# Loads of the third stage moved into the second, and the first rows of the last stage made in the third

**Profiler page.** How to read it: one execution, slowest core, us unless ns; L and a number is a source line. 1 busy time by engine, 2 the same in 40 slices (tenths; PEclk the granted TensorE clock), 3 DMA queues, 4 the chain that set the end, 5 groups by cost and what they waited for, 6 DMA issues and landing times. The chain is left out here.

```text
span 4480.5 us, 59518 instructions
## 1 busy us (share of the span) xinstructions
PE 4262.9 (95%) x21688; PEld 3456.6 (77%) x21688; DVE 2214.4 (49%) x5596; ACT 1532.2 (34%) x3172; POOL 446.0 (10%) x495
## 2 busy tenths in 40 slices
PE   6999998999999999999999998899999997999999
PEld 4767765778888888888888886577777776888887
DVE  3444463786666666666666662334444333222222
ACT  4555553242221212121221211444444442333322
POOL 8888600000000000000000000000000000000000
PEclk7999999999999999999999999899999998999999
DMA  7575735766464545545454555200110005001000
GB/s 212 153 203 141 228 122 220 252 229 234 155 206 152 202 171 194 183 155 209 152 204 145 199 179 169 97 15 29 33 46 29 20 20 216 28 28 56 28 28 38
DMA packets 189372, 602.50 MB, mean 134 GB/s; under 512 B 27960, under 2 KB 40456, under 8 KB 161084
## 3 DMA queue, kind: packets, MB, share of 16 engines
q1 hardware_dynamic: 175164, 548.75, 35.4%
q0 software_dynamic: 13952, 50.34, 4.9%
HBM read 488.85 MB, written 109.20 MB: 133 GB/s over the span
## 5 line engine op out<-in xcount | busy, mean ns | idle before, releaser
L173 PE MATMUL ff_acc<-ff_w_s,ff_hid_s 128*128 128x512 f32 x3072 | 755.3, 395 | 0.0
L173 PEld LDWEIGHTS ff_acc<-ff_w_s,ff_hid_s 128*128 128x128 f32 x3072 | 569.1, 189 | 118.7
L173 PE MATMUL ff_work<-both_xnT,ff_w_s 128*128 128x512 f32 x2304 | 565.0, 399 | 12.1 <-DVE ff_w_s L1735 12.1
L173 PE MATMUL ff_work<-ff_xnT_s,ff_w_s 128*128 128x512 f32 x2304 | 543.5, 389 | 0.9 <-issue 0.9
L173 PEld LDWEIGHTS ff_work<-both_xnT,ff_w_s 128*128 128x128 f32 x2304 | 436.3, 190 | 117.9 <-DVE ff_w_s L1735 12.6
L173 PEld LDWEIGHTS ff_work<-ff_xnT_s,ff_w_s 128*128 128x128 f32 x2304 | 432.3, 188 | 91.6 <-issue 1.7
L1745 DVE TENSOR_TENSOR ff_hid_s<-ff_hid,ff_hid_s 128x512 fp32r<-128x512 f32 x256 | 176.9, 691 | 611.8 <-ACT ff_hid_s L1657 611.5
L173 PE MATMUL ff_acc<-ff_wcon,ff_room 128*128 128x512 f32 x1536 | 368.6, 390 | 0.0
L173 PE MATMUL ff_work<-ff_room,ff_wexp 128*128 128x512 f32 x1536 | 366.4, 389 | 1.8 <-DVE ff_room L2018 1.8
L1680 ACT ACTIVATE ff_silu<-ff_work,ff_bg 128x512 f32<-128x512 f32 x128 | 88.2, 689 | 751.1 <-PE ff_work L173 751.0
L912 PE MATMUL at_mixed<-at_v,at_ptS 128*128 128x66 f32 (+5 forms) x2560 | 327.2, 276 | 18.1 <-ACT at_ptS L1044 18.1
(11 more groups left out here) (247 smaller groups left out, 5637.5 us busy)
## 6 DMA issues: line engine op xcount, KB each, us to landing
ff_w_s<-scratch_w1s SPq DMA_DIRECT2D x112, 1024.0 KB, 4.8
ff_w_s<-scratch_w2s SPq DMA_DIRECT2D x224, 512.0 KB, 3.6
ff_w_s<-scratch_w1s SPq DMA_DIRECT2D x112, 512.0 KB, 4.1
at_bw<-in_up_w POOLq DMA_DIRECT2D x44, 512.0 KB, 5.6
at_bw<-in_down_w POOLq DMA_DIRECT2D x44, 512.0 KB, 5.8
ff_xin<-scratch_x SPq DMA_DIRECT2D x16, 1024.0 KB, 6.3
scratch_w1s<-ff_w_s SPq DMA_DIRECT2D x16, 1024.0 KB, 4.9
scratch_w2s<-ff_w_s SPq DMA_DIRECT2D x32, 512.0 KB, 5.7
```

The source lines that it names most:

```text
L173: last = pe.matmul(out, lhsT(x), rhs(y), start=start and k == 0, stop=stop and k == 2)
```

**Old kernel.**

| | before |
|---|---|
| time, median of 3 | 4483.93 us (4483.88 to 4491.23) |
| profiled execution, its own time | 4482.34 us |
| span of its trace | 4480.5 us |
| TensorE busy with matmuls | 4262.9 us (95%) |
| VectorE busy | 2214.4 us (49%) |
| ScalarE busy | 1532.2 us (34%) |
| GpSimd busy | 446.0 us (10%) |
| mean granted TensorE clock | 0.976 of full speed |
| DRAM read and written | 488.85 MB and 109.20 MB, 133 GB/s over the span |

**Task.**

```python
x = x + _L0_xattn_ref(_layernorm(x), ctx, ctx, w_q, b_q, w_k, b_k, w_v, b_v, w_o, b_o)
x = x + _L0_ffn_ref(_layernorm(x), ...)      # silu(h@Wg+bg)*(h@Wu+bu)@Wd+bd + top-8 experts
# third: q = h@w_q; k, v = split(ctx@w_kv); softmax(q k / 8) v
#        out = relu(out@w_out1)@w_out2;  (out-mean)*rsqrt(var+1e-5)*gamma
x = x + _L1_xattn_ref(_layernorm(x), ctx, ...)
# last: gelu(butterfly(h@W_exp+b_exp)+up_bias) -> butterfly -> @W_con+b_con+down_bias
x = x + _L1_ffn_ref(_layernorm(x), ...)
```

**Change tried.** The last block of the second stage asks for the context and the key and value weights of the third (`load_next`), into buffers that both stages share. The third stage waits for the store of the second stage's last block (`x2_stored`) ahead of its first load, of rows; ScalarE and VectorE take the first rows' norm and the splitting of `wq` between key tiles. Its last block normalises, turns and splits block 0 of its own result, into buffers that it shares with the last stage, and loads the first 4 of 16 pieces of the expansion weights. The last stage has no part ahead of its loop: semaphores are raised in place of it. Stages no longer wait for their last block's store. The first stage's `fold` stays on chip for the second and is no longer stored and loaded. Not printed: further renaming of buffers to shared ones and the sizes of these.

```diff
+WEXP_FIRST = 4
...
-        usual = [(kind, b + off, i) for kind, off, i in FILLS[layer].get(k, []) if 0 <= b + off < BLOCKS]
+        usual = [(kind, b + off, i) for kind, off, i in FILLS[layer].get(k, [])
+                 if 0 <= b + off < BLOCKS + (layer if kind == "xt" else 0)]
...
-        wq_s = sb("wq_s", [P, 2, DC, HEADS * dk], F32R)
+        wq_s = shared["wq_s"] if layer else sb("wq_s", [P, 2, DC, HEADS * dk], F32R)
...
-        xin = sb("xin", [P, TILES, D])
+        xin = shared["xin"] if layer else sb("xin", [P, TILES, D])
...
                 rows_of = lambda t: t.rearrange("p t d -> p (t d)")
-                for c in range(DC):
-                    sp.dma_start(ctx_k[:, c, :, :], a["ctxT"][:, c * P:(c + 1) * P, :].rearrange("b p s -> p b s")).then_inc(z["ctx_loaded"], 16)
                 if layer:
-                    for n in range(HALVES):
-                        sp.dma_start(wkv[:, :, n * 512:(n + 1) * 512], pieces(a["wkv1"])[:, :, n * 512:(n + 1) * 512]).then_inc(z[f"wk_loaded{n}"], 16)
+
+                    sp.wait_ge(s["x2_stored"], 16)
                 else:
+                    for c in range(DC):
+                        sp.dma_start(ctx_k[:, c, :, :], a["ctxT"][:, c * P:(c + 1) * P, :].rearrange("b p s -> p b s")).then_inc(z["ctx_loaded"], 16)
                     sp.dma_start(wk[:, :, :], pieces(a["wkT0"])).then_inc(z["wk_loaded0"], 16)
                     sp.dma_start(bk[:, :], a["bk0"]).then_inc(z["bk_loaded"], 16)
                 sp.dma_start(xin[:, :, :], rows_of(x_in[0])).then_inc(z["x_loaded"], 16)
-                sp.dma_start(ctx_r[:, :, :], a["ctxR"].rearrange("(c p) s -> p c s", p=P)).then_inc(z["rest_loaded"], 16)
+                if not layer:
+                    sp.dma_start(ctx_r[:, :, :], a["ctxR"].rearrange("(c p) s -> p c s", p=P)).then_inc(z["rest_loaded"], 16)
                 if layer:
-                    for n in range(HALVES):
-                        m = slice((HALVES + n) * 512, (HALVES + n + 1) * 512)
-                        sp.dma_start(wkv[:, :, m], pieces(a["wkv1"])[:, :, m]).then_inc(z[f"wv_loaded{n}"], 16)
...
-                if not layer:
-                    sp.wait_ge(z["fold_low"], DC)
-                    sp.dma_start(s["fold"], fold[:, :, :, :].bitcast(F32).rearrange("p x c n -> p (x c n)")).then_inc(z["fold_kept"], 16)
...
-                        sp.dma_start(rows_of(x_out[b]), y[:, :, :]).then_inc(z["stored"], 16)
+                        sp.dma_start(rows_of(x_out[b]), y[:, :, :]).then_inc(z["stored"] if b + 1 < BLOCKS else s["x3_stored"], 16)
...
+                        if layer and b + 2 == BLOCKS and k == 11:
+                            sp.wait_ge(z["xt"], BLOCKS * DC)
+                            sp.wait_ge(z["stored"], 16)
+                            sp.dma_start(xin[:, :, :], rows_of(x_out[0])).then_inc(z["x_loaded"], 16)
+                        if layer and b == BLOCKS - 1 and k == 6:
+
+                            sp.wait_ge(z["q_done"], BLOCKS * FT)
+                            sp.dma_start(shared["wexp"][:, :, :, :, :].bitcast(F32).rearrange("p j x c n -> p j (x c n)"),
+                                         s["wexp"][0:WEXP_FIRST].rearrange("j p n -> p j n")).then_inc(s["wexp_first"], 16)
...
-                sp.wait_ge(z["stored"], BLOCKS * 16)
+                sp.wait_ge(z["stored"], (BLOCKS - layer) * 16)
...
                 def k_(b, f):
-                    pe.wait_ge(z["ctx_loaded"], DC * 16)
-                    pe.wait_ge(z[f"wk_loaded{f // 4}"], 16)
+                    if layer:
+                        pe.wait_ge(s["kv_first"], KV_LOADS * 16)
+                    else:
+                        pe.wait_ge(z["ctx_loaded"], DC * 16)
+                        pe.wait_ge(z["wk_loaded0"], 16)
...
-                for what in first[:FT]:
-                    drain(*what)
                 act.wait_ge(z["eps_done"], 1)
-                deviations_of(0)
-                rows_normalised(0, range(TILES))
-                if not layer:
+                if layer:
+
+                    for what in first[:3]:
+                        drain(*what)
+                    deviations_of(0)
+                    for what in first[3:5]:
+                        drain(*what)
+                    rows_normalised(0, range(TILES))
+                    for f in range(5, FT):
+                        drain(*first[f])
+                        if f > 5:
+                            raw_high(2 * f - 12)
+                            raw_high(2 * f - 11)
+                else:
+                    for what in first[:FT]:
+                        drain(*what)
+                    deviations_of(0)
+                    rows_normalised(0, range(TILES))
                     act.wait_ge(z["bq_loaded"], 16)
                     act.mul(bqs[:, :], bq[:, :], scale).then_inc(z["bqs_done"], 1)
                     act.wait_ge(z["bqs_done"], 1)
-                for r in range(AT_ONCE):
-                    raw_high(r)
+                    for r in range(AT_ONCE):
+                        raw_high(r)
...
-                    more = b + 1 < BLOCKS
+                    more = b + 1 < BLOCKS + layer
...
 
-                for what in first[:FT]:
-                    drain(*what)
-                rows_statistics(0, range(TILES))
-                rows_shift(0)
-                for what in first[FT:FT + HALVES]:
-                    drain(*what)
-                for r in range(AT_ONCE):
-                    raw_low(r)
+                if layer:
+                    for what in first[:3]:
+                        drain(*what)
+                    rows_statistics(0, range(TILES))
+                    for what in first[3:5]:
+                        drain(*what)
+                    rows_shift(0)
+                    for f in range(5, FT):
+                        drain(*first[f])
+                        if f > 5:
+                            raw_low(2 * f - 12)
+                            raw_low(2 * f - 11)
+                    for what in first[FT:FT + HALVES]:
+                        drain(*what)
+                else:
+                    for what in first[:FT]:
+                        drain(*what)
+                    rows_statistics(0, range(TILES))
+                    rows_shift(0)
+                    for what in first[FT:FT + HALVES]:
+                        drain(*what)
+                    for r in range(AT_ONCE):
+                        raw_low(r)
...
-                    sp.dma_start(x_out[it].rearrange("p t d -> p (t d)"), xres[:, :, :]).then_inc(z["stored"], 16)
+                    sp.dma_start(x_out[it].rearrange("p t d -> p (t d)"), xres[:, :, :]).then_inc(z["stored"] if it < BLOCKS - 1 else s["x2_stored"], 16)
+
+                def load_next():
+
+                    y, wkv = shared["next_y"], shared["wkv"]
+                    CT = DC * BATCH * CTX
+                    place = y[:, :, :].rearrange("p t d -> p (t d)")
+                    sp.wait_ge(z["xn_ready"], BLOCKS * TILES)
+                    for c in range(DC):
+                        sp.dma_start(place[:, 0:CT].rearrange("p (c b s) -> p c b s", c=DC, b=BATCH)[:, c, :, :],
+                                     a["ctxT"][:, c * P:(c + 1) * P, :].rearrange("b p s -> p b s")).then_inc(s["kv_first"], 16)
+                    sp.dma_start(place[:, CT:CT + DC * BATCH * REM].rearrange("p (c s) -> p c s", c=DC),
+                                 a["ctxR"].rearrange("(c p) s -> p c s", p=P)).then_inc(s["kv_first"], 16)
+                    sp.wait_ge(z["scored"], BLOCKS * TILES)
+                    sp.wait_ge(z["first"], (BLOCKS - 1) * UNITS0)
+                    for n in range(4):
+                        sp.dma_start(wkv[n][:, :, :], a["wkv1"].rearrange("(c p) n -> p c n", p=P)[:, :, n * 512:(n + 1) * 512]).then_inc(s["kv_first"], 16)
...
+                        if u == 12 and not more:
+                            load_next()
                 store_out(BLOCKS - 1)
-                sp.wait_ge(z["stored"], BLOCKS * 16)
+                sp.wait_ge(z["stored"], (BLOCKS - 1) * 16)
...
-        wexp = sb("wexp", [P, FI, 2, DC, P], F32R)
+        wexp = sb("wexp", [P, FI - WEXP_FIRST, 2, DC, P], F32R)
+        exp_at = lambda i: shared["wexp"][:, i, :, :, :] if i < WEXP_FIRST else wexp[:, i - WEXP_FIRST, :, :, :]
...
+        room = shared["room"]
+        xnT = shared["xnT"]
...
+        bh, bias = sb("bh", [P, FI]), shared["bias"]
+        xin, xres, xn = shared["rows"], shared["y"], shared["xn"]
+        act_out = shared["act"]
...
-                sp.dma_start(xin[:, :, :], x_in[0].rearrange("p t d -> p (t d)")).then_inc(z["x_loaded"], 16)
-                sp.dma_start(bh[:, :], s["bexp"]).then_inc(z["b_loaded"], 16)
+
+                sp.sem_inc(z["x_loaded"], 16)
+                sp.dma_start(bh[:, :], s["bexp"]).then_inc(z["bh_loaded"], 16)
                 for k, name in enumerate(("b_con", "down_bias")):
```

(119 more changed lines are left out.)

18 lines of the change are left out of this document (8 added, 10 removed).

**Estimate beforehand.** TensorE was taken to bound both ends of the change, its idle time paid in full. Net gains of 15 us at the first hole and 12 at the second take 27 off 4483.9, giving 4457 us, range 4447 to 4468.

**Outcome.** The edit hardly moved the run time (-0.47%).

| | before | after |
|---|---|---|
| time, median | 4483.91 us (4482.58 to 4491.23, 4 runs) | 4462.28 us (4456.79 to 4466.64, 4 runs) |
| ratio, 95% interval | | 0.9953 (0.994 to 0.9965) |
| profiled execution, its own time | 4482.34 us | 4466.64 us |
| span of its trace | 4480.5 us | 4464.9 us |

The change makes the kernel 21.6 us faster by the medians; 4457 was forecast, with 4447 to 4468 as the range. The two traces lie 15.6 us apart. The page after: the span, TensorE's busy time, the granted clock in 40 slices, and the two costliest groups of the last stage (busy us, mean ns of one, idle us).

A forecast was written before the change was run, and what follows sets the result against it.

The forecast's parts named there:

- both holes: TensorE's idle times before the third stage's keys and before the last stage's expansion products; net gains 15 and 12 us.
- The keys start 12.8 us earlier: Start of third stage: TensorE's 16.74 us wait for weights shrinks, keys starting near 2784.8, 12.8 us gained.
- Normalising and splitting inside the key products: Start of third stage: waits around turning the rows shrink by about 5 us, against 3 us of new stall.
- The last stage starts 19 us earlier: Change to last stage: store, load, normalising, turning and splitting leave the 29.87 us hole; start near 3743.8, 19 us gained.
- Its price: Given back: 3.2 us of transposes, about 2 of waits in the last attention block, estimated 2 of lowered clock.
- Keeping the fold on chip: First stage's fold kept for the second: claimed to be worth nothing measurable.
- The failed step: Last stage's products after the hole: only an estimated 2 us of lowered clock was charged.
- The strongest way to no gain: 4.8 MB of early loads queue ahead of feed-forward weights; could cost all 27 us and 7 more, ending at 4491.

**Why the prediction was right, and where it was wrong.**

The forecast of 4457 us (4447 to 4468) held with 4462.28, and both holes closed as described: TensorE's idle time ahead of the third stage, and that ahead of the last. The two changeovers gave about 28 us in the traces (12.6 and 8.3 at the first; 17.9 less 7.8 and 2.7 at the second), where 27 were forecast. That the total came near as well is in part luck, for two terms were missing and partly cancel. The main fact about the measured outcome is this: 18 us are lost in the last stage, because the new layout puts the operands of its products at different places of a 256 byte grid; the other missing term is a second stage that became 7.4 us shorter. With 480 unused bytes ahead of the last stage's weights, and nothing else changed, the new kernel took 4445.65 us, 0.9913 of before; with a gap of the same size ahead of the last stage's rows, the old kernel took 4502.7 us.

- *The keys start 12.8 us earlier, for the weights are there and nothing waits for the store.* Right: idle time ahead of the keys fell from 16.74 to 4.11 us, 12.6.
- *Normalising and splitting inside the key products is worth 5 us and costs 3 of new stall.* The net, 2 us, was too small. From the first key product to the first score the time fell by 8.3 us (62.3 to 54.0). The 5.19 us wait between the halves of turning the rows became three waits of about 0.44; the rows landed 7.3 us behind the first key product, while the third key tile was worked off, and the only stall among the key products is 0.46 us in place of 3. With the old order put back and the loads left early, the stretch took 60.1 us and the kernel 4469.67, so the order itself is worth 6.1 us. The sum also left out the clock behind the 5.19 us wait, which was granted 0.50 for 10.2 us in the kernel before: the products of the 52 remaining context rows took 9.56, 7.68 and 8.56 us in the three traces with that wait, and 7.07 after. The other 2 us of the 8.3 have no cause shown; two traces with the old order and the old loads, with the last stage's rows at different places, already differ by as much (62.3 and 60.1).
- *The last stage starts 19 us earlier.* 17.9: the hole fell from 29.87 to 11.95 us.
- *Its price is 5 us of turning inside the last attention block and 2 us of clock.* Near, at 6.4 and 2.7: from the first to the last scores of that block 6.4 us more passed (93.0 to 99.4), with waits of 1.76 and 1.06 us at the turned rows among them, and the first 36 products took 10.86 us at a granted 0.73 against 8.16 at full clock, 2.7 us. The query products of the third stage, whose operands agreed on the grid before (160 and 160) and no longer do (128 and 160), cost an estimated 2 us more: 236.6 ns from one to the next before and 239.1 after, over 768 of them.
- *Keeping the fold on chip is worth nothing.* Open, but it may be wrong: the second stage became 7.4 us shorter, 5.1 of it in its first block, where an early wait of TensorE on VectorE fell from 6.52 to 0.87 us. The first block took 264.4 to 264.8 us in all five traces with the fold kept on chip, and 269.5 and 271.5 in the two without. The 2 MB load of the fold no longer stands among that block's first weights; whether it is this was not tried.
- *The failed step: that after the hole the last stage's products differ from the old ones by nothing but 2 us of clock.* The sum has no term for them, as if a product's pace went by its shape alone. Each of 2688 of the 3072 took 233.3 ns in place of 226.7, at a granted clock of 1.00 in both, which is 18 us. Weights at remainder 160 and rows at 128 did it; at 128 and 128 the stage took 720.4 us in place of 738.5. The diff shows the move that did it: rows and hidden values went into buffers that the last two stages share, while the weights stayed in the last stage's own, behind a 4 byte buffer that takes 32.

The strongest way to no gain, early loads that starve the second stage's weights, did not happen: the second stage's last block took 238.5 us before and 238.4 after.

The Trainium skill, on the page "TensorE: Matmul & The Clock Gate", in the part "What happens when you issue a matmul", says that TensorE has two independent read ports, so that "Loading the next tile's weights doesn't steal SBUF read bandwidth from the running matmul". Whoever takes from this that the place of an operand cannot matter would expect the last stage at 717.7 us and 2.7 of clock, 720.4 in all; the measurement is 738.5 with the operands apart and 720.4 with them together, and it decides. That it is these two reads that meet is not shown; only the dependence on the addresses is.

The medians are 21.6 us apart and the two traces 15.6, as the traced run of the changed kernel is the slowest of its four (4466.64 us, median 4462.28). A single trace varies by as much: the first stage alone took between 757.6 and 772.8 us in the seven traces of this study, on code that hardly differs.

**What to carry to other kernels.**

When a buffer moves, look at the pace of every product that reads it, not only at the waits around it: a mean that shifted by 5 to 7 ns over 2688 matmuls here ate up as much as the closed hole ahead of the last stage had brought (18 us against 17.9). In a kernel with products like these, give both operands the same start on a 256 byte grid; small buffers (an epsilon, statistics) go behind the large ones or get padded. And when work is drawn forward over a change of stage, move the loads and the engine orders together, as each brought its own part here.

**What the runs showed of the hardware.**

- With 128 columns of weights and 512 moving elements of split fp32, products in a row take 226.7 ns when both operands start at the same remainder of 256 bytes, and 233 to 235 ns when the remainders are 32 or 96 bytes apart. Remainders 128 apart are slow too: 48 such products in a row at the end of the third stage took 11.47 us with operands at 160 and 32, and 11.17 with both at 128; the scores of the experts in the kernel before (160 and 32) took 232.9 ns each. Equal remainders of 256 that differ on 512 are at full pace (720.3 us for the last stage, against 720.4 with the same remainder of 512). Why the place matters is not shown.
- The slow pace outlasts its cause. Behind a slow group, a group with equal remainders takes its first seven or eight products at 224 to 241 ns and only then falls to 226.7, so units of twelve came to 2.76 us. In stages where short and long products alternate little of the gain is seen: the third stage's queries went only from 239 to 236 ns when their operands were put together.
- The change from the second to the third stage costs 4.1 us from TensorE's last product to its next when no store is waited for (4.11 or 4.12 in all five traces with the early loads), 1.6 of it after VectorE's last sum.
- In each of the three traces with the 5.19 us wait of TensorE the granted clock fell from 1.00 to 0.50 within it (for 10.2 us in the kernel before); with waits of 0.44 us in its place it stayed at 1.00.
